# Second buffers, shared head sums, routing weights on GpSimd and a new order in a two-layer transformer kernel

**Profiler page.** The page is one execution under the profiler, slowest core; times in us unless marked ns, Lnnn a source line. Parts: engine busy times, 40 slices in busy tenths (PEclk is TensorE's granted clock), DMA queues, the critical chain, the costliest instruction groups (busy, mean ns, idle before and its releaser), DMA issues.

```text
span 272.4 us, 5602 instructions
## 1 busy us (share of the span) xinstructions
PE 251.5 (92%) x2053; PEld 172.1 (63%) x2053; DVE 198.7 (73%) x529; ACT 172.0 (63%) x323; POOL 78.0 (29%) x94
## 2 busy tenths in 40 slices
PE   8999999898999899979998999889999998899894
PEld 6645666534776577536785776456865776577584
DVE  2539678966676899986768899975878988714473
ACT  1666752684966748887757768878657581573530
POOL 8049812105356021108632211055450220001000
PEclk9999999977999999999999999999999999999999
DMA  5500165250000490260003800630005314300001
GB/s 142 241 0 0 49 188 86 109 124 0 2 4 0 129 193 2 113 136 24 2 1 116 192 13 2 196 74 2 4 35 149 51 60 122 89 4 2 0 0 39
DMA packets 15258, 18.36 MB, mean 67 GB/s; under 512 B 1152, under 2 KB 9344, under 8 KB 15232
## 3 DMA queue, kind: packets, MB, share of 16 engines
q1 hardware_dynamic: 15232, 18.02, 25.0%
HBM read 10.67 MB, written 7.34 MB: 66 GB/s over the span
## 4 chain that ended last, share of the span: by engine, by line
PE 54%; issue 15%; DVE 14%; ACT 10%; POOL 3%; DMA 2%; SPq 0%; POOLq 0%; ACTq 0%
PE psA L1413 5%; PE psD L1593 4%; PE psO L1689 4%; PE psA L1369 3%; PE psA L1423 3%; PE psO L1435 2%; DVE E L967 2%; PE psD L1352 2%; PE psC L1640 2%; ACT lnx L551 2%; ACT Qm L577 2%; PE psA L1357 2%; DMA ctx<-in_ctx 2%; DVE hrec L964 2%; PE psA L1448 2%
## 5 line engine op out<-in xcount | busy, mean ns | idle before, releaser
L483 POOL TENSOR_TENSOR hs<-E 128x512 f32<-128x512 f32 x16 | 21.9, 1367 | 61.3 <-ACT E L593 61.3
L1352 PE MATMUL psD<-onesr 128*128 128x512 f32 x97 | 31.8, 452 | 1.0 <-POOL onesr L443 1.0
L956 DVE TENSOR_REDUCE negM<-psA 128x128 fp32r<-128x1024 f32 x14 | 17.1, 1224 | 16.4 <-PE psA L1413 14.7
L463 POOL TENSOR_TENSOR lnrs<-lnve,nhalf 128x2 f32<-128x2 f32 x16 | 11.7, 733 | 55.0 <-DVE lnve L922 55.0
L704 ACT ACTIVATE E<-psC 128x1024 f32<-128x1024 f32 x16 | 16.5, 1028 | 15.1 <-PE psC L1577 14.9
L1352 PEld LDWEIGHTS psD<-onesr 128*128 128x128 f32 x97 | 18.7, 207 | 6.8 <-issue 2.9
L1689 PE MATMUL psO<-pack,hid 128*128 128x128 f32 x160 | 21.3, 277 | 0.0
L1689 PEld LDWEIGHTS psO<-pack,hid 128*128 128x128 f32 x160 | 20.0, 191 | 1.5 <-DVE hid L1138 0.7
L967 DVE TENSOR_TENSOR E<-E,hrec 128x1024 f32<-128x1024 f32 x16 | 19.8, 1240 | 0.5
L1413 PE MATMUL psA<-Qm,Kg 64*128 64x512 f32 x56 | 16.3, 660 | 3.2 <-ACT Kg L571 2.2
L1036 DVE TENSOR_REDUCE negM<-psC 128x8 f32<-128x1024 f32 x14 | 17.0, 1218 | 2.8 <-PE psC L1539 2.8
(11 more groups left out here) (232 smaller groups left out, 637.7 us busy)
## 6 DMA issues: line engine op xcount, KB each, us to landing
KS<-k_stack SPq DMA_DIRECT2D x8, 384.0 KB, 5.9
QS<-q_stack SPq DMA_DIRECT2D x12, 192.0 KB
k_stack<-Kh SPq DMA_DIRECT2D x8, 256.0 KB, 2.9
q_stack<-Qh SPq DMA_DIRECT2D x6, 256.0 KB, 2.3
xin<-in_x SPq DMA_DIRECT2D x4, 256.0 KB, 4.5
ctx<-in_ctx SPq DMA_DIRECT2D x4, 256.0 KB, 4.2
k_stack<-Kl SPq DMA_DIRECT2D x4, 256.0 KB, 2.2
out<-y SPq DMA_DIRECT2D x4, 256.0 KB, 4.2
```

What stands on the lines that cost most here:

```text
L483: p.tensor_tensor(hs[:, 0:4], e[:, 0:4], e[:, 4:8], ALU.add).then_inc(hs_step, 1)
L956: v.tensor_reduce(negM0[:], scores0(g, b)[:, :].rearrange("p (h q) -> p q h", h=H0), AX.X, ALU.max, negate=True).then_inc(m0_ready, 1)
L1352: t.matmul(ps, onesr[:], onesr[:].unsqueeze(1).to_broadcast([128, 4, 128]), start=True, stop=True)
```

**Starting point.**

- median of 3 runs: 274.12 us (273.18 to 275.82)
- the profiled execution: 274.32 us, span in the trace 272.4 us
- busy in the span: PE 251.5, DVE 198.7, ACT 172.0, POOL 78.0 us
- head, up to the first transposed input of group 1: 0 to 52.7 us
- the three middle rounds: 59.8, 57.1 and about 51.4 us, cut at the transposed inputs, the last at 221.0 us
- tail: 221.0 to 272.4 us
- the chain that ended last: PE 54%, issue 15%, DVE 14%, ACT 10%, POOL 3%, DMA 2%

**Computes.**

```python
x = x + L0_xattn(layernorm(x), ctx, ctx)     # 8 heads, softmax over the HEADS axis (axis=1)
x = x + L0_ffn(layernorm(x), rhs)            # both sides quantized to int8, one 128x128 product
x = x + L1_xattn(layernorm(x), ctx, ctx, mask, bq, bk, bv)   # 16 heads of 8, softmax over keys
x = x + L1_ffn(layernorm(x))                 # router softmax, top 6 of 8 experts (64 wide), one shared expert (128 wide)

# L1_ffn
scores = softmax(x @ router_w)
topk_w, topk_idx = top_k(scores, 6)
f_all = (silu(x @ w_gate[e]) * (x @ w_up[e])) @ w_down[e]    # every expert e
y = sum(picked * topk_w) + silu(x @ ws_gate) * (x @ ws_up) @ ws_down
```

**Modification.** It gives the input `xin` and the turned maxima `MX` a second buffer, so that the input of group g + 1 is loaded, its statistics taken and its normalization and transposed copy done in round g. In the head VectorE computes the head sums of batches 1 and 3 (`a2_headsum`), and GpSimd those of 0 and 2. The routing weights are copied from PSUM by ScalarE (`c2_wcopy`), and the product with them runs on GpSimd (`c2_weigh`) instead of VectorE. The lists of all engines are put into a new order; fillers change places in head and tail, and the three of each middle round go.

```diff
-        xin, ctx = sb("xin", [128, GB, D]), sb("ctx", [128, GB, D])
+        xin, ctx = [sb(f"xin{i}", [128, GB, D]) for i in range(2)], sb("ctx", [128, GB, D])
+        hsv = sb("hsv", [128, 6, S])
-        MX = sb("MX", [128, 2, S], F32R)
+        MX = [sb(f"MX{i}", [128, 2, S], F32R) for i in range(2)]
+        wc = [sb(f"wc{i}", [128, T]) for i in range(2)]
+        def turned(m, b):
+            return MX[(m + b) % 2 if m == NG - 1 else m % 2]
...
             def load_x(g):
-                if g > 0:
+                if g > 1:
                     for h in range(2):
-                        sp.wait_ge(full[f"A{h}"], upto(g - 1, f"O0p{h}"))
-                sp.dma_start(xin[:], x_d[bass.ts(g, GB)].rearrange("b t d -> t b d")).then_inc(s_x, 16)
+                        sp.wait_ge(full[f"A{h}"], upto(g - 2, f"O0p{h}"))
+                sp.dma_start(xin[g % 2][:], x_d[bass.ts(g, GB)].rearrange("b t d -> t b d")).then_inc(s_x[g % 2], 16)
...
 # GpSimd
+            def c2_weigh(m, i):
+                n, bU, use = NB * m + i, bank_of(m, f"U{i}"), f"W{i - 1}"
+                pool.wait_ge(drained[bank_of(m, use)], upto(m, use))
+                pool.wait_ge(drained[bU], upto(m, f"U{i}"))
+                if i >= 2:
+                    pool.wait_ge(down_done, n - 1)
+                elif m > 0:
+                    pool.wait_ge(down_done, n - 2)
+                p.tensor_tensor(hid[i % 2][:], sg[i % 2][:], wc[i % 2][:], ALU.mult).then_inc(weighed, 1)
             def stage_a(g):
+                zero_values()
+                rstd(0, g)
+                rstd(0, g + 1)
                 zero_queries()
-                rstd(0, g)
+                zero_rows()
                 fills(g)
-                zero_values()
                 headsum(g, 0)
...
             def both(g):
                 m = g - 1
...
+                rstd_half(2, g, 0)
+                c2_weigh(m, 1)
+                c2_weigh(m, 2)
+                rstd_half(2, g, 1)
+                c2_weigh(m, 3)
+                c2_weigh(m, 4)
+                if has_next(g):
+                    headsum(g + 1, 0)
...
 # ScalarE
+            def c2_wcopy(m, i):
+                use = f"W{i - 1}"
+                wfull(use, m)
+                wait(act, weighed, NC * m + i - 2)
+                bW = bank_of(m, use)
+                a.copy(wc[i % 2][:], bank[bW]).then_inc(drained[bW], 1)
             def c2_silu(m, i):
                 wfull(f"G{i}", m)
-                if i >= 2:
-                    last = "U0" if i == 2 else f"W{i - 3}"
-                    act.wait_ge(drained[bank_of(m, last)], upto(m, last))
+                if i == 0:
+                    wait(act, weighed, NC * m)
+                elif i == 2:
+                    act.wait_ge(drained[bank_of(m, "U0")], upto(m, "U0"))
+                elif i > 2:
+                    act.wait_ge(weighed, NC * m + i - 2)
...
             def both(g):
                 m = g - 1
-                a1_ln(g)
-                a3_q1_low(m, 1)
-                a1_t(g)
                 a1_tc(g)
                 a1_q(g)
                 a1_k(g)
                 a1_diag(g)
-                a1_fill(g)
                 a2_exp(g, 0)
-                a1_v(g)
                 c1_exp(m, 0)
...
+                if has_next(g):
+                    a1_ln(g + 1)
+                a3_q1(g, 1)
+                a3_q1_low(g, 1)
+                if has_next(g):
+                    a1_t(g + 1)
                 warm_exp()
-                a3_q1(g, 1)
...
 # VectorE
+            def a2_headsum(g, b):
+                k = b // 2
+                dve.wait_ge(exp0, GB * g + b + 1)
+                e = E0[b % 2]
+                v.tensor_tensor(hsv[:, 0:4], e[:, 0:4], e[:, 4:8], ALU.add).then_inc(hsv_step, 1)
+                dve.wait_ge(hsv_step, 2 * k + 1)
+                v.tensor_tensor(hsv[:, 4:6], hsv[:, 0:2], hsv[:, 2:4], ALU.add).then_inc(hsv_step, 1)
+                dve.wait_ge(hsv_step, 2 * k + 2)
+                v.tensor_tensor(hsum[b % 2][:], hsv[:, 4], hsv[:, 5], ALU.add).then_inc(hsv_ready, 1)
-            def c2_weigh(m, i):
-                n, bU = NB * m + i, bank_of(m, f"U{i}")
-                wfull(f"W{i - 1}", m)
-                dve.wait_ge(drained[bU], upto(m, f"U{i}"))
-                if i >= 2:
-                    dve.wait_ge(down_done, n - 1)
-                bW = bank_of(m, f"W{i - 1}")
-                v.tensor_tensor(hid[i % 2][:], sg[i % 2][:], bank[bW], ALU.mult).then_inc(drained[bW], 1)
...
 # TensorE, both(g)
                 c1_scores(m, 0)
                 c1_scores(m, 1)
-                a2_bias(g, 1)
+                a2_scores(g, 1)
                 c1_scores(m, 2)
                 c1_scores(m, 3)
+                a2_bias(g, 1)
                 c1_av(m, 0)
-                a2_scores(g, 2)
                 c1_scores(m, 4)
                 c1_scores(m, 5)
-                a2_av(g, 0)
-                a2_bias(g, 2)
+                a2_scores(g, 2)
                 c1_av(m, 1)
                 c1_scores(m, 6)
-                a2_scores(g, 3)
                 c1_scores(m, 7)
...
                 a3_k1(g)
+                c2_router(m)
+                a3_k1_split(g)
                 a2_av(g, 2)
-                a3_k1_split(g)
-                spin(2, "T3", m)
-                c2_t(m)
+                c2_lgT(m)
                 a3_v1(g)
-                c2_router(m)
-                spin(1, "lgT", m)
-                c2_lgT(m)
-                a3_qT(g, 0)
+                c2_up(m, 0)
                 c2_gate(m, 0)
...
```

More of the change, by code:

```diff
@@ L237, in build @@
         s_pack = [sem(f"s_pack{i}") for i in range(4)]
-        s_mask, s_x, s_ctx, s_mk, s_out = sem("s_mask"), sem("s_x"), sem("s_ctx"), sem("s_mk"), sem("s_out")
+        s_mask, s_ctx, s_mk, s_out = sem("s_mask"), sem("s_ctx"), sem("s_mk"), sem("s_out")
+        s_x = [sem(f"s_x{i}") for i in range(2)]
         zero_v, zero_r, zero_q = sem("zero_v"), sem("zero_r"), sem("zero_q")
@@ L266, in half_cols, with summed @@
             return slice(256 * h, 256 * h + 256)
+        def summed(g, b):
+            return b // 2 if g == 0 else GB * g + b - 2
         def bank3(name, n=GB):
@@ L400, in stage_a @@
                 load_ctx(g)
+                load_x(g + 1)
                 load_pack(1)
@@ L495, in stage_a, with both, stage_c @@
             def stage_a(g):
+                zero_values()
+                rstd(0, g)
+                rstd(0, g + 1)
                 zero_queries()
-                rstd(0, g)
+                zero_rows()
                 fills(g)
-                zero_values()
                 headsum(g, 0)
+                headsum(g, 2)
+                rstd_half(1, g, 0)
+                rstd_half(1, g, 1)
+                rstd_half(2, g, 0)
+                rstd_half(2, g, 1)
+                headsum(g + 1, 0)
+            def both(g):
+                m = g - 1
+                bias_residual(m)
                 headsum(g, 1)
-                zero_rows()
+                fills(g)
                 headsum(g, 2)
+                if has_next(g):
+                    rstd(0, g + 1)
+                rstd(3, m)
                 headsum(g, 3)
                 rstd_half(1, g, 0)
[L507 to L513, removed]
+                rstd_half(1, g, 1)
+                rstd_half(2, g, 0)
+                c2_weigh(m, 1)
+                c2_weigh(m, 2)
+                rstd_half(2, g, 1)
+                c2_weigh(m, 3)
+                c2_weigh(m, 4)
+                if has_next(g):
+                    headsum(g + 1, 0)
+            def stage_c(m):
                 bias_residual(m)
[L515 to L518, removed]
                 rstd(3, m)
[L520 to L527, removed]
+                c2_weigh(m, 1)
+                c2_weigh(m, 2)
+                c2_weigh(m, 3)
+                c2_weigh(m, 4)
             skewed(stage_a, both, stage_c)
@@ L772, in stage_a @@
             def stage_a(g):
+                a1_ln(g)
                 a1_tc(g)
-                a1_ln(g)
+                identity_r()
+                a1_t(g)
                 a1_k(g)
-                a1_t(g)
                 a1_q(g)
-                identity_r()
+                a1_v(g)
                 a1_fill(g)
@@ L830, in both @@
                 c1_exp(m, 7)
+                a1_fill(g)
                 c1_out(m, 1)
+                c2_oT(m, 0)
+                a2_exp(g, 2)
+                c2_x3(m, 0)
+                c2_oT(m, 1)
+                c2_x3(m, 1)
+                a2_exp(g, 3)
                 a3_o0(g, 0)
[L833 to L836, removed]
+                c2_ln(m)
                 a3_ctx(g)
-                c2_x3(m, 1)
+                c2_t(m)
                 a3_k1(g)
-                c2_ln(m)
+                c2_router(m)
+                a3_x1(g, 0)
                 a3_k1_low(g)
-                c2_t(m)
-                a3_x1(g, 0)
+                c2_exp(m)
                 normalize_half(1, x1, g, 0)
-                c2_router(m)
                 a3_v1(g)
```

(104 more changed lines are left out.)

210 lines of the change are left out of this document (103 added, 107 removed).

**After the run.** The edit cost 6.5% of the run time.

The changed kernel takes 291.19 us (290.63 to 291.37), the kernel before 274.39 us beside it: 1.065 times as long, 95% interval 1.059 to 1.070. The forecast was 266 us. Some executions take some 2% longer than the fastest of the same kernel; the ratios in this text leave these slow runs out, while the medians have them all.

The account below looks back on a forecast made before the run. TensorE was taken to set the pace of the middle rounds (busy 53.34 of 57.10 us). Gains of 3.0, 4.7 and 2.3 us sum to 10.0; four fifths, 8.0 us, were kept, giving 266 us, range 259 to 273.

Parts of the forecast that it names:

- a fifth of its gains: Whole kernel: of 10.0 us summed gains, four fifths (8.0 us) kept, the rest expected to be given back by new waits.
- removing the three fillers per round: Middle rounds, TensorE: three filler matmuls go, 1.01 us a round, 3.0 us in three rounds.
- The second input buffer: Borders between rounds: input normalization runs before the border, one of 1.55 us a round counted, 4.7 us in all.
- The head: Head, GpSimd: memset moves away (0.89 us), VectorE takes two of four head sums (1.37 us counted); 2.3 us gained.
- The longer chain of the routing weights: Weights' multiply: 0.66 us on VectorE becomes 0.59 us ScalarE copy plus 1.37 us GpSimd multiply, taken as hidden in the rounds.
- The forecast's rival: Expert chunks: 1.30 us longer chain exposed for half of 16 or more, giving back 10.4 us, 276.5 us; slower: 0.13.

**Why the prediction was wrong.**

The forecast was 266 us (259 to 273); the kernel took 291.2.

**Main cause.** In the new order TensorE stands in places where it did not stand before, and behind them its clock falls to 1.2 GHz: 24.9 us of the span at that level, 13.7 of them in the tail, against 7.1 before. One more wait that keeps GpSimd's last head sum off VectorE's normalization took 6.5 us off the changed kernel (290.7 to 284.2). The queries read ahead of the input load and store took 3.4 us (287.3), fillers in the idle stretches 4.3 (286.5), TensorE's old order at the head of the tail 3.1 (287.6). All four together reached 278.2 us: 12.5 of the 16.8 us lost. The forecast had put aside a fifth of its gains, 2.0 us, for new waits, and that is the term it had wrong by the most. Some of the 12.5 us may be a gain that the old order could have had as well: the kernel before had its own 7.1 us at 1.2 GHz, most of them in the first middle round, and was not run with such fillers. About 4.8 us stay. With all four edits the kernel is 8.7 us longer than the kernel before from the router's transposed input to the next group's input, three rounds together, and 2.2 us longer in the tail, and 6.8 us shorter elsewhere. Those 8.7 us none of the four edits touches: without them it was 7.8.

**The step that failed first: removing the three fillers per round counted as a gain of 3.0 us.** They had been taken as TensorE's own work because it was busy for 53 of 57 us. But all three stood in waits for ScalarE, as the timeline of the kernel before shows:

```profile
87.14 0.88 ACT L551 ACTIVATE lnx<-x,lnnm,lnrs 128x128 f32<-128x128 f32 x2
...
87.56 0.62 PE L1352 MATMUL psC<-onesr 128*128 128x512 f32 x2
...
88.07 0.66 PE L1357 MATMUL psC<-pack,lnx 128*128 128x128 f32 x4
...
91.03 0.39 PE L1352 MATMUL psE<-onesr 128*128 128x512 f32 x1
91.23 0.57 ACT L738 COPY lgs<-psC 8x512 f32<-8x512 f32 x1 [0.37 <-PE psC L1642]
...
91.86 0.66 PE L1655 MATMUL psE<-pack,lgs 128*128 128x128 f32 x4 [0.44 <-ACT lgs L738]
```

Two fillers run while ScalarE normalizes its half of the router's input, which is done at 88.02, and the transposition starts at 88.07. The third runs while the logits are on their way, and TensorE stands for another 0.44 us behind it. The other two rounds look the same, so taking the fillers out of these places could gain nothing. After the change 1.1 us of idle time stood ahead of the transposition in each round, behind the slowed VectorE pair. With 35 more fillers in waits the changed kernel was 4.3 us faster. Here fillers in waits kept the clock at a small cost.

**The second input buffer counted for 4.7 us at the borders.** It did what it was meant to do: the normalization left the border, and the turned maxima were ready 1.3 to 2.5 us earlier per round. But the next thing the scores need are the queries, which come back from DRAM. In the first round the scores started at 65.2 us before and after, the second time behind a wait of 4.2 us. The forecast had not asked what ends last once the normalization is gone. The new load also went in front of the queries in the one DMA queue, but with the reads issued first that wait was still 3.7 us. Over the three borders the time from transposed input to first scores grew by 0.8 us; with all four edits it is 1.5 us below the kernel before.

**The head counted for 2.3 us: the mechanism was right, the size not.** It gave 1.2 us, and 0.5 in a second execution.

**The longer chain of the routing weights counted as hidden in the rounds.** It is not. Moved alone into the old lists it made the kernel 13 us slower (288.0 against 274.7). In the changed kernel 1.5 us more passed in each of the first two rounds from the transposed routing weights to the next input, where this chain runs. The last down product came 16.6 us after the transposed routing weights instead of 14.5, in all three rounds, and just as late in every run that kept the multiply on GpSimd in the new lists, with much low clock or with hardly any; so the clock is not the reason. Another 1.3 us per round lies ahead of it, between router input and routing weights. Router input to next input was 27.2 us instead of 24.4 in the first round. Putting the multiply back on VectorE inside the new lists made things much worse (315.2 us), because TensorE's new order relies on the copy to free a PSUM bank. The forecast's rival, that the longer chain shows for half of the 16 chunks, named this direction, with 276.5 us; the 12.5 us that the four edits took away lie elsewhere. What the chain costs in the changed lists stays open: no run separates it from the VectorE work that the new order moved into the same stretch.

**What the forecast left out: VectorE's instructions can become longer beside GpSimd's.** It took instruction lengths from the trace before and expected them to stay. The two 344 ns VectorE instructions ahead of the router took 0.88 to 1.32 us each in the middle rounds, because the new order runs a GpSimd sum beside them; with that sum held back until they were done they took 344 ns again. The Trainium skill, "GPSIMD Engine Reference", section "1. Specifications", says that GpSimd's way to SBUF is shared with VectorE and that they contend when a VectorE instruction has two SBUF inputs or runs in a 2-port mode. The trace agrees for an addition of two SBUF tensors, which took 0.93 to 0.94 us when it started during GpSimd's multiply and 0.42 otherwise. The pair reads one SBUF tensor, and in which mode it runs no row here shows.

**What to carry to other kernels.**

Before taking a step off the critical path, ask what ends last behind it, and when that was issued; if the answer is a transfer, look at what the change puts ahead of it in the queue. Before moving work to GpSimd, look at which VectorE instructions will run beside it, since their lengths from the old trace need not hold. When TensorE must wait, the wait is not the whole price: read the granted clock of the next few microseconds, and look in the old trace for what TensorE waits for behind a filler before taking the filler out.

**What the runs showed of the hardware.**

- VectorE's 128 x 128 tensor_scalar with both ends in SBUF took 0.88 to 1.32 us beside GpSimd's additions, 0.34 us without them; beside GpSimd's small `pow` on 128 x 2 numbers, in the kernel before, it stayed at 0.34.
- In an idle stretch of 4.2 us TensorE's granted clock fell to 0.50, and it was back at 1.00 4.7 us after work resumed (at 65.2; the window from 68 to 71 us has 0.69, so its first 1.9 us were at 0.50). In the tail of the changed kernel the clock was 0.50 for about 13 us with waits of 0.6 to 0.8 us for VectorE in between, although TensorE was busy for most of that time; with fillers in those waits it stayed at 1.00. The Trainium skill, "TensorE: Matmul & The Clock Gate", section "HAM oscillation — how this bites in real kernels", describes a kernel whose clock falls in every wait for DMA so that each burst of matmuls starts slow; the trace agrees for the wait of 4.2 us for the queries. In the tail the waits were for VectorE.
- Where the clock falls differs between executions of one kernel: in one of the changed kernel the second round's wait for queries was 2.1 us and the clock fell at 127.9 us; in another the wait was 0.9 us and the clock fell at 149.8 and 183.9 instead, while the totals agreed within half a per cent.
